# GpSimd's wait for the filled expert slots: ahead of the batch loop, or at the first scatter

## The chip, the cores and the metric

The kernel runs on one core of one Trainium2 chip. The metric is the device time of one execution in microseconds (us), taken as the median of several runs. The profile is one execution of the same program, taken by the hardware profiler. TensorE is PE in its rows (PEld is its weight load), VectorE is DVE, ScalarE is ACT, GpSimd is POOL, SyncE is SP; SPq, ACTq and POOLq are the instructions by which an engine issues DMAs or waits.

## The reference

One layer on x of 16 batches by 128 rows by 256 features: gated cross-attention, then a mixture of 64 experts with a shared feed-forward network beside it. Cut to what matters here:

```python
x = x + tanh(g_xattn[0]) * attention(layernorm(x), ctx_512, ...)
h = layernorm(x).reshape(-1, 256)                     # 2048 rows
scores = softmax(h @ gate_w.T)                        # 64 experts
topk_w, topk_idx = top_k(scores, 6)                   # six experts a row
buf = zeros((64, 384, 256)).at[expert, place].add(h_rows)
y = at each row the weighted sum of its experts' outputs
x = x + tanh(g_ffn[0]) * (y + shared_swiglu(h))
```

A row's place in an expert's buffer is its rank among the rows that chose this expert. Places that no row takes stay empty.

## The kernel before, in words

Each engine has its own program (lines 305, 372, 527, 657 and 974), and they meet only at semaphores, so the order of an engine's work is the order in which its program is written, and a wait holds everything that is written behind it on that engine. The work has four stages.

1. Weights are loaded by SyncE (lines 308 to 326) and fused. In the same queue, behind the last weight, SyncE issues the **fills**: four DMAs (line 332) that write every slot of `xbuf`, 24576 rows of 274 numbers in HBM, with empty rows, and two (line 335) that write zeros into the two result tensors `y2`. The four count up `init_done` to 64, the two `homes_clear` to 32.
2. The **batch loop**: 16 batches, each engine with its own `step(c)`. In step c, TensorE does the attention scores of batches c and c+1, projects the output of batch c-1 (line 779), makes the queries of batch c+1 (line 732) and turns the new rows of batch c-1 (`turn_rows2`, line 797); VectorE does the maxima, the normalising of the probabilities, the residual and second layer norm of batch c-1 (`residual`, lines 1041 to 1045, and `norm2`, line 1051), and the routing of batches c-2 and c-3.
3. GpSimd has a part in each step. `root(c-1)` (lines 440 and 442) turns a variance into a reciprocal root for `norm2`; `place_home(c-1)` (line 429) writes the rows' own numbers; `rows_low(c-2)` (line 448) splits rows; `keys(c+1)` (line 412) and `keys_turned(c+2)` (line 405) lay out the keys of later batches; and `scatter(c-4)` (line 456) writes the routed rows of batch c-4 into their slots of `xbuf`, six indirect DMAs for a batch. The first scatter thus stands at the end of step 4.
4. The experts: SyncE loads the slots of one expert after another from `xbuf`, TensorE does its matmuls, GpSimd adds the results to `y2` with indirect DMAs.

The wait in question is line 484. It stands on GpSimd behind the split of the shared weights (lines 476 to 481) and a wait for the fused output weights (`wo_done`, line 483), and ahead of the loop:

```python
            pool.wait_ge(wo_done, HP)
            pool.wait_ge(init_done, 64)
            for c in range(B):
                step(c)
```

A scatter may not overtake the fills, since an empty row that lands later would wipe out a routed one. Nothing else in GpSimd's first four steps touches `xbuf`. VectorE's `norm2(0)` waits for `rstd2_ready`, which `root(0)` counts up, and TensorE's `turn_rows2(0)` waits for `norm2(0)`.

Of the kernel before, what the change touches and what calls it, by code (L numbers as in the profile page):

```python
# [76 lines left out]
def program(nc, x, ctx_in, gates, consts, wkcq0, wkcq1, wqr0, wqr1, wkr, wq, wkv, wo, gw, shgu, shd, shd2, ew, ew2, out):  # L77
    cols, const_width = const_columns()
    with ExitStack() as stack:
# [11 lines left out]
        def sem(name):  # L91
            return stack.enter_context(nc.semaphore(name))
# [147 lines left out]
        init_done, init_ready = sem("init_done"), sem("init_ready")  # L240
# [50 lines left out]
        def load_values(eng, row, first, last):  # L291

            _, values = nc.values_load_multi_w_load_instructions(
                row[0:1, first:last], (eng.engine,), min_val=0, max_val=16 * (N + 1), skip_runtime_bounds_check_because="no expert has more than N rows")
            return {first + k: value for k, value in enumerate(values)}
# [77 lines left out]
        def _(pool):  # L373
# [74 lines left out]
                pool.tensor_tensor(low, x2T[:, b % 2, :, :], high.bitcast(F32), ALU.subtract).then_inc(x2low_ready, 1)  # L448

            def scatter(b, choices=range(TOPK)):  # L450
                if 0 in choices:
                    pool.wait_ge(home_ready, b + 1)
                    pool.wait_ge(w6_ready, b + 1)
                    pool.wait_ge(slot_ready, b + 1)
                for k in choices:
                    pool.indirect_dma_start(  # L456
                        xbuf, bass.IndirectOffsetOnAxis(ap=slot_row[:, b % NX, k:k + 1], axis=0),
                        xrow[:, b % NX, :], None, bounds_check=SLOTS - 1, oob_is_err=False).then_inc(scattered[b % NX], 16)

            def step(c):  # L460
                if there(c - 1):
                    root(c - 1)
                    place_home(c - 1)
                if there(c - 2):
                    rows_low(c - 2)
                if there(c + 1) and c > 0:
                    keys(c + 1)
                if there(c + 2):
                    keys_turned(c + 2)
                if there(c - 4):  # L470
                    scatter(c - 4)
# [9 lines left out]
            pool.wait_ge(split_step, 6)  # L481

            pool.wait_ge(wo_done, HP)
            pool.wait_ge(init_done, 64)
            for c in range(B):
                step(c)

            scatter(B - 4, range(4))
            root(B - 1)
            place_home(B - 1)  # L490
            scatter(B - 4, range(4, TOPK))
            scatter(B - 3)
            rows_low(B - 2)
# [820 lines left out]
```

## Time and profile before

| what | value |
|---|---|
| median of 3 runs | 752.77 us (752.59 to 752.78) |
| the profiled execution's own time | 747.99 us |
| its span in the trace | 746.2 us |
| TensorE's mean granted clock | 0.962 |
| PE busy | 663.9 us, 89% of the span |
| DVE busy | 450.6 us, 60% |
| ACT busy | 338.5 us, 45% |
| POOL busy | 389.6 us, 52% |

The span begins with the first instruction and ends with the last; the profiled execution takes 1.8 us more than its span. Times of an instruction are counted from the start of the span. A row of the timeline gives the start, the duration, the engine, the line, the operation, output and input, how often it came in a row, and in brackets for how long the engine had been idle just before it and what released it. In the table of waits, "POOL ... <- DMA ..." says which engine and line waited for which. The granted clock is 1.00 at TensorE's higher level (2.4 GHz) and 0.50 at its lower one (1.2 GHz).

### The profile page before, as it was taken

The numbers are of one execution on the slowest core, as the hardware profiler recorded it, in microseconds if no ns is written. First come the engines' busy times: TensorE is split into PE (matmuls) and PEld (weight loads), VectorE is DVE, ScalarE is ACT, GpSimd is POOL, SyncE is SP. The second block draws the span as 40 slices with busy tenths as digits, with TensorE's granted clock in tenths as the row PEclk, the third lists the DMA queues.
The fourth block names the chain that finished last, engine by engine and source line by source line (L and its number), as shares of the span: only waits on it lengthen the run. The fifth ranks groups of instructions, "written<-read, shape, count | busy, mean of one in ns | idle before, by whom it ended". The sixth has DMA issues, their size and how long they took to land.

```text
span 746.2 us, 12536 instructions
## 1 busy us (share of the span) xinstructions
PE 663.9 (89%) x4028; PEld 560.4 (75%) x4028; DVE 450.6 (60%) x1156; ACT 338.5 (45%) x1021; POOL 389.6 (52%) x371
## 2 busy tenths in 40 slices
PE   3997807999999999989989999999999999999930
PEld 1576607888878888867878888888888888888830
DVE  0834704898899899987545555445455545545406
ACT  1145405677667776754214344334444434434320
POOL 3653003245766576667403565656666666565650
PEclk9998968999999999999999999999999999999975
DMA  9999996001111111222455999999999999999759
GB/s 266 420 356 355 353 368 230 1 33 61 46 62 69 54 46 61 77 71 97 137 180 148 238 251 250 238 221 254 225 256 266 267 248 247 244 210 261 167 68 326
DMA packets 89784, 144.19 MB, mean 193 GB/s; under 512 B 8080, under 2 KB 63728, under 8 KB 89328
## 3 DMA queue, kind: packets, MB, share of 16 engines
q1 hardware_dynamic: 62352, 108.58, 44.9%
q0 software_dynamic: 23472, 30.65, 22.0%
q10 hardware_dynamic: 3888, 4.04, 1.6%
q8 instruction: 41, 0.67, 0.4%
q14 instruction: 31, 0.25, 0.1%
HBM read 78.58 MB, written 64.65 MB: 192 GB/s over the span
## 4 chain that ended last, share of the span: by engine, by line
PE 71%; SPq 9%; DMA 8%; DVE 5%; issue 3%; ACT 3%; POOL 2%; POOLq 0%; ACTq 0%
PE SC L926 24%; PE A L947 8%; PE A L946 8%; DMA xbuf<-empty 7%; PE A L732 6%; SPq L332 6%; PE SC L746 6%; PE bank L779 5%; PE bank L847 4%; PE A L767 4%; PE SC L869 3%; PE A L884 2%; DVE qT_low L1021 2%; ACT qT_high L555 2%; POOL xbuf L456 1%
## 5 line engine op out<-in xcount | busy, mean ns | idle before, releaser
L501 POOL DMA_INDIRECT y<-yo_all,home x131 | 202.7, 1547 | 156.5 <-ACT yo_all L636 75.6
L926 PE MATMUL SC<-xnT_all,w_o 128*128 128x256 f32 (+3 forms) x876 | 190.2, 369 | 0.0
L926 PEld LDWEIGHTS SC<-xnT_all,w_o 128*128 128x128 f32 (+1 forms) x876 | 150.9, 187 | 19.7 <-issue 0.3
L636 ACT ACTIVATE yo_all<-A,chosen 128x256 f32<-128x256 f32 x192 | 76.9, 471 | 88.3 <-PE A L947 88.3
L456 POOL DMA_INDIRECT xbuf<-xrow,slot_row x96 | 96.0, 1000 | 27.4 <-issue 26.8
L1237 DVE TENSOR_TENSOR kvT_all<-xnT_all,SC 128x384 f32<-128x384 f32 x64 | 35.5, 554 | 120.7 <-PE SC L926 120.7
L565 ACT ACTIVATE probs<-SC,negmax 128x128 f32<-128x128 f32 x256 | 89.7, 398 | 10.6 <-DVE negmax L1034 10.5
L1175 DVE COPY xnT_all<-bank 128x384 f32<-128x384 f32 x128 | 65.4, 553 | 30.7 <-PE bank L847 30.7
L946 PE MATMUL A<-w_o,kvT_all 128*128 128x256 f32 x274 | 81.6, 379 | 1.4 <-ACT yo_all L636 1.4
L947 PE MATMUL A<-t,qT 128*128 128x256 f32 x274 | 81.6, 379 | 0.0
L646 ACT ACTIVATE xnT_all<-SC 48x384 f32<-48x384 f32 x64 | 30.9, 483 | 79.9 <-PE SC L926 79.9
L565 ACT ACTIVATION_READ_ACCUMULATOR probs<-SC,negmax 128x1 f32 x256 | 61.2, 239 | 0.0
L732 PE MATMUL A<-xnT_all,fused 128*128 128x128 f32 x512 | 59.8, 275 | 0.9 <-DVE fused L1006 0.9
L732 PEld LDWEIGHTS A<-xnT_all,fused 128*128 128x128 f32 x512 | 58.5, 192 | 1.1 <-DVE fused L1006 1.1
L946 PEld LDWEIGHTS A<-w_o,kvT_all 128*128 128x128 f32 x274 | 52.1, 190 | 9.5 <-issue 1.8
L947 PEld LDWEIGHTS A<-t,qT 128*128 128x128 f32 x274 | 52.1, 190 | 7.0
L643 ACT ACTIVATE xnT_all<-SC 128x384 f32<-128x384 f32 x64 | 31.4, 490 | 33.4 <-PE SC L926 29.0
L1034 DVE TENSOR_REDUCE negmax<-SC 128x8 f32<-128x1024 f32 x32 | 39.0, 1217 | 11.5 <-PE SC L746 11.5
L746 PE MATMUL SC<-kv_pair_high,qT_high 128*128 128x256 f32 x128 | 40.0, 312 | 3.3 <-DVE qT_low L1021 2.4
L847 PE MATMUL bank<-cst,fused 128*128 128x128 f32 x274 | 40.4, 273 | 1.7 <-issue 1.7
L847 PEld LDWEIGHTS bank<-cst,fused 128*128 128x128 f32 x274 | 33.9, 141 | 8.1 <-issue 1.9
L1061 DVE TENSOR_TENSOR probs<-probs,rsum 128x1024 f32<-128x1024 f32 x32 | 39.2, 1225 | 1.1
(159 smaller groups left out, 1150.5 us busy)
## 6 DMA issues: line engine op xcount, KB each, us to landing
w_o<-ew SPq DMA_DIRECT2D x64, 496.0 KB, 4.0
xbuf<-empty SPq DMA_DIRECT2D x4, 6576.0 KB, 49.0
fused<-xbuf SPq DMA_DIRECT2D x64, 411.0 KB, 5.9
y<-zrow SPq DMA_DIRECT2D x2, 2432.0 KB, 29.6
t<-ew SPq DMA_DIRECT2D x64, 48.0 KB, 4.7
y<-yo_all,home POOLq DMA_INDIRECT x131, 6.0
x_all<-x SPq DMA_DIRECT2D x4, 512.0 KB, 13.6
w_q<-wq SPq DMA_DIRECT2D x2, 1024.0 KB, 16.9
```

The costliest lines, as they stand in the source:

```text
L332: sp.dma_start(slots_of[:, k * part:(k + 1) * part, :, :], empty[:, :, :].unsqueeze(1).broadcast_to([P, part, FILL, RW])).then_inc(init_do ...
L456: pool.indirect_dma_start(xbuf, bass.IndirectOffsetOnAxis(ap=slot_row[:, b % NX, k:k + 1], axis=0), xrow[:, b % NX, :], None, bounds_check ...
L501: pool.indirect_dma_start(y2[e % 2], bass.IndirectOffsetOnAxis(ap=home[:, e % NS, j:j + 1], axis=0), yo[e % 4][:, j, :], None, compute_op= ...
L565: ins = act.activation(probs[:, g, n * P:(n + 1) * P], SC[g][:, n * P:(n + 1) * P], ACT.Exp, bias=negmax[:, q, h:h + 1], accum_out=sums[:, ...
L636: ins = act.activation(yo[e % 4][:, j, :], yps(j), ACT.Copy, scale=chosen[:, e % NS, 0, j:j + 1])
L732: mm = pe.matmul(A[:, a * P:(a + 1) * P], WA[:, d, a * P:(a + 1) * P], xnT_all[:, d, b * P:(b + 1) * P], start=(d == 0), stop=(d == DCH - 1))
L746: mm = pe.matmul(SC[g][:, 2 * n * P:2 * (n + 1) * P], qT_parts[x][:, g * HH // 2 + n, :], kv_pair_parts[k][:, q, :], start=((k, x) == PART ...
L847: tile = lambda d, j: pe.transpose(xt_ps[d][:, j * P:(j + 1) * P], X[e % 4][:, j, d * P:(d + 1) * P], ident)
L926: mm = pe.matmul(ps[:, lo:hi], w[:, d, a:b], XT[e % 2][:, d, lo:hi], start=(d == 0), stop=(d == DCH - 1))
L946: pe.matmul(yps(j), h0[q][:, j * P:(j + 1) * P], w_e[e % 4][:, DCH * GUW:EW], start=True, stop=False)
L947: return pe.matmul(yps(j), h1[q][:, j * P:(j + 1) * P], w_e2[e % 4], start=False, stop=True)
L1175: dve.tensor_copy(XT[e % 2][:, d, :], xt_ps[d]).then_inc(xt_ready, 1)
```

## The change

The wait for `init_done` is taken from its place ahead of GpSimd's loop and put at the head of `scatter`, for batch 0 alone. No instruction that computes or moves data is added, taken away or put in another order on any engine.

```diff
             def scatter(b, choices=range(TOPK)):
+                if b == 0:
+                    pool.wait_ge(init_done, 64)
                 if 0 in choices:
                     pool.wait_ge(home_ready, b + 1)
                     pool.wait_ge(w6_ready, b + 1)
...
             pool.wait_ge(wo_done, HP)
-            pool.wait_ge(init_done, 64)
             for c in range(B):
                 step(c)
```

On GpSimd, at the start of the loop (the last split of a shared weight, then `keys_turned(2)` of step 0 and `root(0)` of step 1); a row is an instruction with the semaphores that it waits for:

```order
 L434 CAST w_sd_high<-w_sd 96x256 [waits split_step]
 L436 TENSOR_TENSOR w_sd_low<-w_sd,w_sd_high 96x256 [waits split_step]
-L405 TENSOR_TENSOR kv_pair_high<-kvT_high,cst 128x256 [waits init_done,sc_done,wo_done,split_step]
+L405 TENSOR_TENSOR kv_pair_high<-kvT_high,cst 128x256 [waits sc_done,wo_done,split_step]
 L405 TENSOR_TENSOR kv_pair_low<-kvT_low,cst 128x256
 L440 TENSOR_SCALAR veps<-mv 128x1 [waits var2_ready]
```

The instructions stay in place; `init_done` is gone from the first of them, and the other three semaphores stay.

On GpSimd, at the end of step 4 (`keys_turned(6)`, `scatter(0)`) and the start of step 5 (`root(4)`):

```order
 L405 TENSOR_TENSOR kv_pair_high<-kvT_high,cst 128x256 [waits sc_done]
 L405 TENSOR_TENSOR kv_pair_low<-kvT_low,cst 128x256
-L456 DMA xbuf<-xrow,slot_row 24576x274 [waits slot_ready,w6_ready,home_ready]
-L456 DMA xbuf<-xrow,slot_row 24576x274 x5
+L458 DMA xbuf<-xrow,slot_row 24576x274 [waits w6_ready,slot_ready,home_ready,init_done]
+L458 DMA xbuf<-xrow,slot_row 24576x274 x5
 L440 TENSOR_SCALAR veps<-mv 128x1 [waits var2_ready]
 L442 TENSOR_TENSOR rstd<-veps,mhalf 128x1 [waits eps_ready]
```

Here `init_done` joins the three semaphores of the first of six scatters (line 456 has become 458), 29 instructions further down GpSimd's program. No other engine's waits differ.

## Rows read from the trace of the kernel before

**Rows 1.** The page: granted clock in 40 equal slices; the chain's shares by line.

```profile
PEclk9998968999999999999999999999999999999975
...
PE SC L926 24%; PE A L947 8%; PE A L946 8%; DMA xbuf<-empty 7%; PE A L732 6%; SPq L332 6%; PE SC L746 6%; PE bank L779 5%; PE bank L847 4%; PE A L767 4%; PE SC L869 3%; PE A L884 2%; DVE qT_low L1021 2%; ACT qT_high L555 2%; POOL xbuf L456 1%
```

**Rows 2.** The chain that ended last, 60 to 125 us: start, duration, what.

```profile
64.02 48.83 DMA xbuf<-empty
...
113.07 0.62 POOL kv_pair_high L405
...
114.55 0.59 POOL rstd L442
...
115.17 0.42 DVE xrow L1051
...
115.64 0.69 PE bank L797 x2
```

**Rows 3.** The table of waits, 95 to 135 us: us in total, times, longest.

```profile
POOL kv_pair_high L405 <- DMA xbuf<-empty: 49.6, 1, 49.6
...
DVE xrow L1051 <- POOL rstd L442: 21.3, 1, 21.3
PE bank L797 <- DVE xrow L1051: 20.6, 1, 20.6
```

**Rows 4.** The timeline of TensorE, 81 to 136 us, cut to the marks.

```profile
81.00 1.45 PE L724 MATMUL bank<-w_o,w_kv 128*64 128x256 f32 x8 [0.19 <-DVE WO_low L1016]
...
83.43 0.39 PE L746 MATMUL SC<-kv_pair_high,qT_high 128*128 128x256 f32 x1 [0.98 <-DVE WO_low L1016]
...
93.97 1.08 PE L767 MATMUL A<-probsT,kv_now 128*64 128x512 f32 x4 [0.71 <-DVE qT_low L1021]
...
115.98 0.56 PE L746 MATMUL SC<-kv_pair_high,qT_high 128*128 128x256 f32 x1
...
118.48 0.42 PE L746 MATMUL SC<-kv_pair_high,qT_low 128*128 128x256 f32 x1
...
120.53 0.39 PE L746 MATMUL SC<-kv_pair_high,qT_high 128*128 128x256 f32 x1
...
121.93 0.28 PE L746 MATMUL SC<-kv_pair_high,qT_low 128*128 128x256 f32 x1
...
132.08 0.44 PE L797 MATMUL bank<-cst,xrow 128*128 128x128 f32 x2
...
135.31 0.39 PE L746 MATMUL SC<-kv_pair_high,qT_high 128*128 128x256 f32 x1
```

**Rows 5.** The timeline of VectorE and GpSimd, 88 to 161 us, cut likewise.

```profile
88.96 0.18 DVE L1045 BATCH_NORM_AGGREGATE mv<-stats 128x2 f32<-128x6 f32 x1
...
92.60 1.23 DVE L1021 TENSOR_TENSOR qT_low<-A,qT_high 128x1024 fp32r<-128x1024 f32 x1 [1.78 <-ACT qT_high L555]
...
127.14 0.18 DVE L1045 BATCH_NORM_AGGREGATE mv<-stats 128x2 f32<-128x6 f32 x1
...
127.72 0.58 POOL L442 TENSOR_TENSOR rstd<-veps,mhalf 128x1 f32<-128x1 f32 x1
...
160.91 1.23 POOL L456 DMA_INDIRECT xbuf<-xrow,slot_row  x1 [0.18 <-issue]
```

**Rows 6.** The tile of the zero fills: issues in SP's queue, and issue to landing.

```profile
L335 SPq DMA_DIRECT2D y<-zrow x2: 11409/15150/18892, 83.1 to 102.0; - x2
...
DMA to landing us min/median/max: 23.4/29.6/35.9
```

**Rows 7.** Stretches of the loop: us, busy by engine, PEclk, DMA share, GB/s.

```profile
83.00:94.50 11.50, 10.36 (x88) 9.82 (x88) 7.81 (x11) 5.75 (x19) 0.00 (x0) 1.00 1.06 357
...
142.20:157.00 14.80, 14.54 (x117) 12.59 (x115) 13.19 (x31) 10.52 (x42) 3.60 (x8) 1.00 0.00 1
```

**Rows 8.** DMA queues, 83 to 130 us: packets, MB, share.

```profile
q8 instruction: 2, 0.03, 0.3%
```

**Rows 9.** DMA issues by line: KB, us from issue to landing.

```profile
graw<-gates ACTq DMA_DIRECT2D x1, 1.0 KB, 6.2
```

## The prediction

> **What bounds the kernel now.** I read the page first. Its chain of waits gives the fills of the slots 7% of the span and their issue in SP's queue (line 332) another 6%, beside matmuls nearly everywhere else; and the granted clock, 9 tenths or more in most slices, falls to 6 in the sixth slice, between 93 and 112 us [rows 1]. So there is one place early on where TensorE stands still behind a DMA.
>
> The chain in order of time shows which one. The last fill is issued at 64.02 and lands 48.83 us later, at 112.85. At 113.07 GpSimd makes its first key layout, then the reciprocal root at 114.55; at 115.17 VectorE normalises the rows, and at 115.64 TensorE turns them [rows 2]. The table of waits says how long each had stood: GpSimd 49.6 us for the fill, VectorE 21.3 us for GpSimd, TensorE 20.6 us for VectorE [rows 3]. The wait is a relay: GpSimd holds a 0.6 us root back, and with it all the others.
>
> None of what GpSimd does between 113.07 and its first scatter at 160.91 [rows 2, 5] touches a slot. The other semaphores of the held instruction were ready earlier: the last output weights were fused at 81.00 + 1.45 = 82.45 [rows 4].
>
> **The change part by part.** It removes one wait ahead of step 0 and puts the same wait 29 instructions later. No instruction, DMA or byte is added. None of the 29 issues a DMA, so no queue is reordered; SyncE issues the fills as before.
>
> *What goes.* The marks are the first score matmuls of one step and the next. From step 1 to step 2 they lie at 83.43 and 120.53, 37.10 us apart; the next step begins at 135.31, 14.78 us on [rows 4]. The later step is bound by TensorE, which works 14.54 of 14.80 us there [rows 7], so 14.78 is its floor, and step 1 does the same TensorE work less the ranks. Up to its last mark before the hole (line 767 at 93.97) it kept that pace: 93.97 - 83.43 = 10.54 us. The gain is 37.10 - 14.78 = **22.32 us**.
>
> It has two terms. The idle time is 20.6 us [rows 3]. The rest, 1.7 us, is the clock: after the hole TensorE took 120.53 - 115.64 = 4.89 us from line 797 to the next mark, where the next step took 135.31 - 132.08 = 3.23, which is 1.66 less [rows 2, 4]. The matmuls of line 746 began (118.48 - 115.98) / 11 = 0.227 us apart after the hole and (121.93 - 120.53) / 11 = 0.127 in the step behind [rows 4]. Without the hole there is no slow return, if the clock stays up; in the 11.5 us ahead of it, beside full DMAs, it was 1.00 [rows 7].
>
> *What is late next.* The root needs the variance that VectorE gives at 88.96. In the next step 128.30 - 127.14 = 1.16 us go by from that instruction's start to the root's end [rows 5], so the root would be there at about 90.1. VectorE is busy with line 1021 until 92.60 + 1.23 = 93.83 [rows 5], and normalises only then. GpSimd has 3.7 us to spare, so VectorE's order and TensorE's matmuls set the pace, as in later steps. If that cover were gone, each us beyond 3.7 would be one us of the loop.
>
> *What is added.* GpSimd meets the wait at the end of step 4. The first scatter ran at 160.91 [rows 5], 22.32 us earlier is 138.59; the last fill landed at 112.85, so the wait finds the count reached 25.7 us before. Queued behind it are the six scatters and the next step's root, which VectorE and then TensorE wait for; they lose nothing unless the fills land after 138.6. One more semaphore on an instruction that already waits for three has no row. Below, it can cost nothing; above, the gap that a scatter shows with its three is 0.18 us [rows 5], and it lies off TensorE's path. I take zero.
>
> *What moves beside other work.* Two steps of work now run beside the fills, which had the DMA engines to themselves. The zero fills are issued from 83.1 on, the second at 102.0, and land at 102.0 + 23.4 = 125.4 [rows 6], so the scatters still begin 13 us behind the last of them. Engines do not slow beside the fills: in the 11.5 us from 83.0 the DMA share was full (1.06) and TensorE busy 10.36 us at a clock of 1.00 [rows 7]. The code is another matter, since blocks of instructions come by DMA too; in 83 to 130 us one code queue moved 2 packets [rows 8], about one for each of the two steps of work in that time. The row prices no wait for them, since TensorE shows none between 83 and 94.5; so the sum is zero for code by that row, and at most one small transfer's landing for each packet. The nearest row of one behind a busy queue is the 1 KB of gates, 6.2 us to landing [rows 9]; twice that is 12.4 us. I take zero, because the step from 83.43 met just these conditions.
> The Trainium skill ("DMA: Bandwidth & Descriptors", section "Queues, rings and completion order") says that a DMA engine takes turns between the queues that have work for it, a packet at a time. By that rule the code's packets share every engine with the fills, and the sum would lie between 22.3 and 9.9 us; no row here shows one of them late.
>
> *The sum.* 20.6 + 1.7 - 0 = 22.3 us. Against the profiled execution, 747.99 - 22.3 = 725.7 us. The median of the runs is 752.77, 4.78 above the profiled one, and the trace does not say where those lie; I take the gain off the median: **730.5 us**. Everything behind the loop starts 22.3 us earlier and runs as it did, since it waits for scatters, counts and weights that all come after the loop.
>
> **The rivals.**
>
> *Code comes late beside the fills.* For it: the DMA share is full until about 125 us, and two steps of every engine's code now fall there. Against it: the step from 83.43 ran at full pace. One exposed packet costs 6.2 us, 736.7 us; two give 22.3 - 12.4 = 9.9 us of gain, 742.9 us.
>
> *The wait comes back at the first scatter.* If the fills land x us after 138.6, GpSimd holds root(4), VectorE and TensorE for x. The fills would have to be 25.7 us later than they were, over half of the 48.8 us that the last one took; nothing else asks for that bandwidth. A fill 35 us late gives 9 us of loss, 739.8 us; it would be slower than before only beyond 48 us.
>
> *Slower: the clock stays down in the steps beside the fills.* Place: TensorE, steps 2 to 4, from 95 us to the end of the zero fills and a little beyond. Price: at the lower level the matmuls of line 746 are 0.227 / 0.127 = 1.79 times as far apart, so a step with 14.54 us of busy TensorE takes 26.0 + 0.2 = 26.3 us, 11.5 more. It decides from 22.3 / 11.5 = 1.9 steps on; three such steps cost 34.5 us, a loss of 12.2, 765.0 us. For it: the clock was down in the hole and 8 tenths in the slices around 60 and 120 us [rows 1]. Against it: those lie at or behind pauses of TensorE, and with the fills in full flow it was 1.00 from 83.0 to 94.5 [rows 7].
>
> *Nothing moves.* Some other semaphore holds the first key layout to 113 us, and the time stays at 752.8. The fused weights at 82.45 speak against it; the scores that it also waits for are older still.
>
> **How the numbers follow.** The forecast, 730.5, has a chance of 0.86; late code 0.05; the wait at the scatter 0.03; the clock 0.03; nothing 0.03. A measurement here can tell about 0.2%, 1.5 us, from no change. Faster: 0.86 + 0.05 + 0.03 = 0.94; within 0.2%: 0.03; slower: 0.03. Low end: if half of the 4.78 us that the runs have over the profiled execution lies in the fills, the hole is 2.4 us longer in the runs, 728.1, and I put 728. High end: the clock's 1.7 us not regained and half an exposed code packet, 3.1 us, 735.3, and I put 735. Outside lie most of late code and the three small cases, and a few hundredths of the first.
>
> **What would show it.** Right: GpSimd's first key layout of the loop at about 82.5 us, waiting for the fused weights and no longer for the fills; VectorE's line 1051 at about 93.9 and TensorE's line 797 at about 95, with no row of over 2 us between them in the table of waits; score marks at 83.4, 98.2, 113.0; a clock of 1.00 from 95 to 113; fills landing at about 113 and zeros at 125 as before; the first scatter at about 138.6 with no wait for a DMA; a span of about 724. Wrong: a wait for the fills at the first scatter, idle TensorE put down to issue between 95 and 125 us, score marks over 15 us apart, or a gain that a stage behind the loop gives back.

## The result: 721.95 us, 30.7 us less where 22.3 were forecast

| what | before | after |
|---|---|---|
| median of 4 runs each | 752.68 us (751.12 to 752.78) | 721.95 us (721.27 to 724.76) |
| ratio, with its 95% interval | | 0.9603 [0.9574, 0.9633] |
| the profiled execution | 747.99 us | 721.35 us |
| its span | 746.2 us | 719.5 us |
| TensorE's mean granted clock | 0.962 | 0.983 |

The direction is as forecast and the mechanism too, but the time lies below the range (728 to 735). Lines of the changed kernel stand one or two further down: 746 is now 747, 797 is 798, 1051 is 1052, 456 is 458.

The page of the changed kernel, its second line of work and the granted clock in 40 slices, answers to [rows 1]:

```profile
PE 657.4 (91%) x4028; PEld 555.1 (77%) x4028; DVE 450.9 (63%) x1156; ACT 339.0 (47%) x1021; POOL 390.1 (54%) x371
...
PEclk9999999999999999999999999999999999999985
```

The 6 of the sixth slice is gone. TensorE does the same 4028 matmuls in 6.5 us less busy time, since fewer run at the lower level. The chain that ended last, in order of time (start, duration, what), answers to [rows 2]:

```profile
80.27 1.68 PE SC L747 x12
...
95.13 1.61 PE SC L747 x12
...
109.91 1.61 PE SC L747 x12
...
124.69 1.61 PE SC L747 x12
```

No DMA stands in it here; steps follow one another every 14.78 us from step 2 on. The table of waits, 60 to 330 us (us in total, times, longest), answers to [rows 3]:

```profile
POOL xbuf L458 <- issue: 25.1, 88, 0.3
POOL kv_pair_high L405 <- issue: 16.5, 1, 16.5
...
DVE xrow L1052 <- POOL rstd L442: 0.4, 1, 0.4
```

The 21.3 us for which VectorE stood behind GpSimd's root have become 0.4, and no row names the fills. The timelines of GpSimd and of TensorE, cut to the places of [rows 4, 5]:

```profile
79.43 0.62 POOL L405 TENSOR_TENSOR kv_pair_high<-kvT_high,cst 128x256 fp32r<-128x256 f32 x1 [16.53 <-issue]
...
86.40 0.58 POOL L442 TENSOR_TENSOR rstd<-veps,mhalf 128x1 f32<-128x1 f32 x1
...
135.45 1.23 POOL L458 DMA_INDIRECT xbuf<-xrow,slot_row  x1 [0.18 <-issue]
```

```profile
65.42 1.09 PE L754 MATMUL SC<-cst,probs 128*128 128x128 f32 x8 [0.76 <-DVE probs L1062]
68.22 1.09 PE L754 MATMUL SC<-cst,probs 128*128 128x128 f32 x8 [1.70 <-DVE probs L1062]
...
77.84 1.44 PE L725 MATMUL bank<-w_o,w_kv 128*64 128x256 f32 x8 [0.19 <-DVE WO_low L1017]
...
80.27 0.39 PE L747 MATMUL SC<-kv_pair_high,qT_high 128*128 128x256 f32 x1 [0.99 <-DVE WO_low L1017]
...
91.81 0.44 PE L798 MATMUL bank<-cst,xrow 128*128 128x128 f32 x2
...
95.06 0.39 PE L747 MATMUL SC<-kv_pair_high,qT_high 128*128 128x256 f32 x1
```

GpSimd's first key layout comes 0.15 us after the last output weights are fused (77.84 + 1.44 = 79.28), though the table calls its release "issue". The root is done at 86.98, long before TensorE's line 798 at 91.81. The first scatter waits 0.18 us, the gap that it had before. The windows (us, busy by engine, PEclk, DMA share, GB/s) answer to [rows 7], and the stretch of 35 us behind shows the steps beside the fills:

```profile
80.30:95.06 14.76, 14.05 (x111) 12.10 (x111) 9.04 (x13) 6.40 (x21) 3.27 (x7) 1.00 1.06 348
95.06:130.00 34.94, 33.97 (x272) 30.08 (x271) 28.49 (x61) 26.18 (x107) 7.17 (x14) 1.00 0.98 335
```

TensorE works 33.97 of 34.94 us at full clock beside a full DMA share. The DMA view, 83 to 130 us, answers to [rows 8] and adds the fill that was in flight:

```profile
q8 instruction: 4, 0.07, 0.6%
q14 instruction: 2, 0.02, 0.1%
...
xbuf<-empty SPq DMA_DIRECT2D x1, 6576.0 KB, 50.5
```

Last, the tiles of the fills and of the zero fills in SyncE's queue (issue: shortest, median, longest ns, first and last start), for [rows 6]:

```profile
L332 SPq DMA_DIRECT2D xbuf<-empty x4: 1828/20405/24755, 18.8 to 66.1; - x4
```

```profile
L335 SPq DMA_DIRECT2D y<-zrow x2: 11165/15354/19542, 86.3 to 105.9; - x2
...
DMA to landing us min/median/max: 23.1/29.7/36.3
```

The last fill landed at 66.1 + 50.5 = 116.6 and the last zeros at 105.9 + 23.1 = 129.0, each 3.6 to 3.8 us later than in the profile before [rows 2, 6].

**Where the 30.7 us came from.** The two profiled executions are 747.99 - 721.35 = 26.6 us apart. Their marks tell where: step 1's first scores come 83.43 - 80.27 = 3.16 us earlier, the step behind takes 37.10 - 14.79 = 22.31 us less, the start of the experts gives 1.81 more (it lay in part at the lower clock before), and the last stretch gives about 0.6 back. The other 4.1 us lie between profile and runs: the kernel before took 752.68 - 747.99 = 4.69 us more in the runs than in its profile, the changed one only 721.95 - 721.35 = 0.60. So the term of 22.3 was met in the profile to 0.01 us, and still it was not what the change is worth. Of the rest, 2.6 of the 3.16 us and the 1.81 at the experts are spells at the lower clock that came in one of the two executions and not in the other; further profiles below have such spells with the change and without it.

### The profile page after: what moved, and what is told of

The parts are those of the page before. It is cut to its first block, busy times and chain, and to the rows that moved or that the text cites. A ratio compares the mean times of both kernels' runs of the same rounds, so it can differ in the third digit from the quotient of the medians.

```text
span 719.5 us, 12536 instructions
## 1 busy us (share of the span) xinstructions
PE 657.4 (91%) x4028; PEld 555.1 (77%) x4028; DVE 450.9 (63%) x1156; ACT 339.0 (47%) x1021; POOL 390.1 (54%) x371
## 4 chain that ended last, share of the span: by engine, by line
PE 82%; DVE 6%; ACT 4%; DMA 3%; issue 2%; POOL 1%; SPq 0%; POOLq 0%; ACTq 0%
PE SC L927 24%; PE A L948 8%; PE A L947 8%; PE A L733 8%; PE SC L747 6%; PE bank L780 6%; PE A L768 5%; PE bank L848 4%; PE SC L870 4%; DVE qT_low L1022 3%; PE A L885 2%; ACT qT_high L556 2%; ACT probs L566 2%; PE bank L669 1%; PE bank L670 1%
## 5 line engine op out<-in xcount | busy, mean ns | idle before, releaser
L440 POOL TENSOR_SCALAR veps<-mv 128x1 f32<-128x1 f32 x16 | 3.7, 233 | 76.6 <-DVE mv L1046 76.6
## 6 DMA issues: line engine op xcount, KB each, us to landing
y<-zrow SPq DMA_DIRECT2D x2, 2432.0 KB, 29.7
```

## The experiments

The ratio after each name is to the kernel before on the same chip, which took 748.18 us there (first four runs), 747.94 (next four), 747.62 (next three), 748.19 and 752.03 (the last two).

**c_before and c_after: both kernels again, unchanged.** Which chip the first comparison ran on is not known.

> The kernel before, unchanged, profiled once more and timed again. Measured so far: 752.68 us before, 721.95 after, a gain of 30.7 where the hole between the score marks of step 1 and step 2 explains 22.3. Theory A (the hole plus clock spells): the hole is 37.1 us long as before, within 1 us, and the other 8 us are stretches outside it in which TensorE has the lower clock, in step 0 (2.6 us in the first profile) and at the start of the experts (1.8 us), with some more of them in the timed runs; the time is 752 to 753 and the profile's granted clock is below 1.00 in stretches that neither hold the hole nor stand behind it. Rival B (a longer hole): in most executions the fills land later than in the first profile; marks of step 1 and 2 lie 41 to 45 us apart, and the clock elsewhere is 1.00.

> The changed kernel once more. 722 us within 2. Theory A: score marks 14.78 us apart from step 1 on; what its executions differ by (721.3 to 724.8 so far) is again stretches of lower clock, in step 0 or at the start of the experts, 1.8 to 2.6 us each. Rival B: the differences lie in when the loads and fills land.

c_before 746.97 us, 0.9987 [0.9973, 1.0001]; c_after 723.45 us, 0.9673 [0.9646, 0.9699]: a gain of 24.7 us. No account named ahead of these runs held as it stood. TensorE's timeline of c_before shows why:

```profile
80.53 0.39 PE L746 MATMUL SC<-kv_pair_high,qT_high 128*128 128x256 f32 x1 [0.98 <-DVE WO_low L1016]
...
115.21 0.69 PE L797 MATMUL bank<-cst,xrow 128*128 128x128 f32 x2 [23.06 <-DVE xrow L1051]
...
120.01 0.39 PE L746 MATMUL SC<-kv_pair_high,qT_high 128*128 128x256 f32 x1
```

Step 1 begins 2.90 us earlier than in the first profile (80.53 and 83.43), yet step 2 begins only 0.52 earlier (120.01 and 120.53): the idle time grew from 20.6 us to 23.06. Its chain has the last fill at these times:

```profile
64.43 47.99 DMA xbuf<-empty
```

It lands at 112.42, and line 797 follows 2.79 us behind; in the first profile these were 112.85 and 2.79 [rows 2]. This gave a new theory, the **anchor**: step 2 is tied to the landing of the last fill, whatever lies ahead of it. Whoever makes step 1 earlier only makes the hole longer, and a fill that lands later makes the whole kernel longer. Its rival is that the hole is a pause of fixed length behind step 1.

**e_wait2: the wait at the head of step 2.** If the relay through the root is the mechanism, then a wait that stands ahead of the root of step 2 alone loses one step less than the wait of the kernel before. The edit is shown against the changed kernel.

```diff
             def scatter(b, choices=range(TOPK)):
-                if b == 0:
-                    pool.wait_ge(init_done, 64)
...
             for c in range(B):
+                if c == 2:
+                    pool.wait_ge(init_done, 64)
                 step(c)
```

> The wait stands ahead of step 2 and not at the first scatter: steps 0 and 1 of GpSimd go free, root(1) is held until the fills land. Relay theory: the root of step 2 was ready to start at 102.0 us in the changed kernel and now starts at the landing of the last fill, 113 to 115 us; VectorE normalises about 1 us later and TensorE, which was due at line 798 at 106.8, turns the rows at 114.5 to 117: a hole of 8 to 10 us in step 2, plus up to 1.7 of slow clock, 730 to 734 us. If the gain came from GpSimd's key layouts of steps 0 and 1 and not from the root, the time stays at 722 us. If the place of the wait is all or nothing, it goes back to 752.

730.97 us, 0.9768 [0.974, 0.9796], inside what was expected. Its table of waits:

```profile
POOL veps L440 <- DMA xbuf<-empty: 22.4, 1, 22.4
...
DVE xrow L1052 <- POOL rstd L442: 7.5, 2, 7.1
...
PE bank L798 <- DVE xrow L1052: 6.3, 1, 6.3
```

The same three engines stand in the same order, root, norm, turned rows. GpSimd waits 22.4 us, and TensorE only for the 6.3 by which the landing passes the time when it had need of the rows.

**e_fill6: the fills last longer.** Two more fills of the same size go into an HBM tensor that nobody reads, ahead of the four, and the first scatter waits for all six. This looks for the point from which the wait at the scatter costs.

```diff
+        xspare = nc.dram_tensor("xspare", (SLOTS // 2, RW), F32).ap()
...
+            for k in range(2):
+                sp.dma_start(spare_of[:, k * part:(k + 1) * part, :, :],
+                             empty[:, :, :].unsqueeze(1).broadcast_to([P, part, FILL, RW])).then_inc(init_done, 16)
...
-                    pool.wait_ge(init_done, 64)
+                    pool.wait_ge(init_done, 96)
```

> Two more fills of the same size, into a spare tensor that nothing reads, are issued ahead of the four; the first scatter waits for all six. A fill's issue took 18 to 19 us, so the last one lands some 37 us later, at 150 to 153 us, past the 135.5 at which the first scatter ran. Theory of the first scatter's margin: GpSimd stands at line 463 for about 15 to 17 us, the six scatters end 7.7 us later at 158 to 161, and root(4) starts then and not at 146.3; with its spare 3.7 us TensorE loses 8 to 11 us, plus up to 1.7 of slow clock: 730 to 735 us. If that wait has no power over the loop (its margin is larger than it looks), 722. If scatters beside the zero fills are slow, which now land at about 166, each scatter's row is over 1.3 us long and the time is over 735.

739.24 us, 0.988 [0.9853, 0.9907]: 4 us above the range expected. The wait came, and more behind it than was counted:

```profile
POOL xbuf L463 <- DMA xbuf<-empty: 18.5, 1, 18.5
DVE xrow L1057 <- DMA xbuf<-xrow,slot_row: 16.5, 1, 16.5
...
PE bank L803 <- DVE xrow L1057: 15.8, 1, 15.8
```

GpSimd's timeline of the same kernel:

```profile
153.68 1.23 POOL L463 DMA_INDIRECT xbuf<-xrow,slot_row  x1 [18.46 <-DMA xbuf<-empty]
...
160.34 0.97 POOL L463 DMA_INDIRECT xbuf<-xrow,slot_row  x1 [0.30 <-issue]
...
161.70 0.57 POOL L447 TENSOR_TENSOR rstd<-veps,mhalf 128x1 f32<-128x1 f32 x1
...
166.27 0.25 POOL L434 TENSOR_SCALAR xrow<-cst 128x6 f32<-128x6 f32 x1 [4.00 <-DMA xbuf<-xrow,slot_row]
```

A late fill holds not the root alone. The root was done at 162.27, but `norm2(4)` writes into the row buffer that the scatters of batch 0 read, so VectorE had to wait until the last of them, issued at 160.34, had landed: 5.85 us by the chain, beside zero fills still in flight. The six scatters of batch 0 landed after 5.2 to 7.1 us; in c_after the first seven land after a median of 2.5 us. The cost over c_after is 739.24 - 723.45 = 15.8 us by the medians and 737.7 - 720.3 = 17.4 by the profiled executions; TensorE's idle time ahead of line 803 is 15.78 of it, and behind it TensorE starts at a granted clock of 0.56 (166 to 170 us).

**p_before and p_after: the landing moved alone.** A quarter of a fill (1.64 MB) goes into a spare tensor ahead of the four, in both kernels; the wait counts it too.

```diff
+        xspare = nc.dram_tensor("xspare", (SLOTS // 16, RW), F32).ap()
...
+            sp.dma_start(xspare.rearrange("(p t f) w -> p t f w", p=P, f=FILL),
+                         empty[:, :, :].unsqueeze(1).broadcast_to([P, part // 4, FILL, RW])).then_inc(init_done, 16)
...
-            pool.wait_ge(init_done, 64)
+            pool.wait_ge(init_done, 80)
```

> The kernel before, with a quarter of a fill more (1.64 MB into a spare tensor, ahead of the four), which its wait takes in: at the 357 GB/s of the fills the last fill lands 4.6 us later. Anchor theory (step 2 of the loop begins 7.7 us after the last fill lands, whatever went before): the whole kernel is 4.6 us longer, 752 to 753 us where the kernel before has 748; the gain of the change over it is then about 29 us, as in the first comparison. Rival (a late fill is met by work that moves up): under 2 us longer.

> The changed kernel with the same quarter of a fill. Anchor theory: nothing waits for the fills until 135 us, and they land at about 117 us; the time is the changed kernel's, 722 to 724 us. Rival (the fills' length is paid for either way, by slower work beside them): 726 to 728.

p_before 752.89 us, 1.0063 [1.004, 1.0085]; p_after 723.52 us, 0.9662 [0.9636, 0.9689]. The same 1.64 MB cost the kernel before 4.95 us, with a landing 3.5 to 4.2 us later in its one profile than in the profiles of the kernel before at 112.42 to 113.18; and p_after stands within 0.1 us of c_after (723.45) and 1.3 above c_after2 (722.23, below), both on other chips. The chain of p_before and its TensorE:

```profile
67.66 48.98 DMA xbuf<-empty
```

```profile
119.44 0.69 PE L800 MATMUL bank<-cst,xrow 128*128 128x128 f32 x2 [25.14 <-DVE xrow L1054]
```

The landing is at 116.64, 2.80 us ahead of the turned rows again.

**d_before and d_after: step 0 made longer.** 52 transposes that nobody reads run at the end of TensorE's step 0 and take 5.83 us in d_after's chain.

```diff
                 if c == 0:
+                    for k in range(52):
+                        pe.transpose(M[:, 0:P], const["tri"], ident)
                     fuse_out()
```

> The kernel before, with 52 more transposes of a constant at the end of TensorE's step 0, into a bank that is free there and is written anew behind it: 52 times 0.117 us, 6.1 us. Anchor theory: the first step reaches its stop 6 us later and waits 6 us less; step 2 begins where it did, 7.7 us after the last fill; the time is that of the kernel before, 747 to 749 us, and the time between the score marks of step 1 and step 2 is 31 to 34 us and not 37. The reading of my prediction (the hole is a fixed 22.3 us that stands behind step 1): 6 us longer, 753 to 755.

> The changed kernel with the same 52 transposes. Anchor theory: no stop takes them in, so the whole kernel is 6.1 us longer, 728 to 731 us. If TensorE's step 0 had slack of its own ahead of step 1, less.

d_before 746.58 us, 0.9986 [0.9969, 1.0002]: not longer at all. TensorE's pause shrank to 15.7 us and the turned rows came where they always do, at 115.41:

```profile
115.41 0.69 PE L797 MATMUL bank<-cst,xrow 128*128 128x128 f32 x2 [15.74 <-DVE xrow L1053]
```

d_after took 727.4 us, 0.9718 [0.9699, 0.9738]: 3.9 us more than p_after, where 6.1 were expected. That the same transposes cost one kernel nothing and the other something tells the anchor from a fixed pause. The size is short only behind the loop. The first scores of step 1 in d_after and then in p_after:

```profile
88.19 0.38 PE L747 MATMUL SC<-kv_pair_high,qT_high 128*128 128x256 f32 x1 [0.98 <-DVE WO_low L1019]
```

```profile
82.00 0.39 PE L750 MATMUL SC<-kv_pair_high,qT_high 128*128 128x256 f32 x1 [0.98 <-DVE WO_low L1020]
```

That is 6.19 us, as expected, and TensorE's matmuls stay 6.2 us apart up to the start of the experts. There p_after ran in part at the lower clock (0.89 from 360 to 375 us) and d_after did not (1.00), which gives back 2.1 us; the last stretch gives back 1.0, and the spans of the two executions lie 726.5 - 723.4 = 3.1 us apart. That the medians' 3.9 has the same reason is likely and not shown.

**c_before2, c_after2 and k_after: a third chip, and the pauses filled.** The two kernels were run again, and beside them a version that fills TensorE's two short pauses, in step 0 and ahead of the first expert, with transposes that nobody reads.

```diff
+                if c == 0:
+                    for k in range(12):
+                        pe.transpose(M[:, 0:P], const["tri"], ident)
                 if there(c):
                     turn_probs(c, 1)
...
             pe.wait_ge(hs_ready, 3 * N // SG)
+            for k in range(14):
+                pe.transpose(SC[1][:, SG:SG + P], const["tri"], ident)
             pe.wait_ge(shout_ready, N // SG)
```

> The kernel before, unchanged, in another job. So far 747 to 748 us where the first comparison had 752.7. Anchor theory: whatever the time is, TensorE's line 797 of step 1 begins 2.8 us behind the landing of the last fill, and the time follows that landing: 748 us with a landing at 112.4 to 112.9 us, and 752.7 only with one near 117. Rival: a time of 752 with a landing at 113, the rest of it being lower clock elsewhere.

> The changed kernel, unchanged, in the same job: 721 to 725 us wherever the fills land. Its runs differ by stretches of lower clock in step 0 (about 2 us) and at the start of the experts (1.8 us).

> The changed kernel with transposes of a constant in two pauses of TensorE: 12 in step 0 between the two halves of the probabilities (a pause of 1.7 us), 14 ahead of the first expert (a pause of 1.7 us), both into banks that are free there. Clock theory: the pauses are filled, the clock stays at its higher level in step 0 and at the start of the experts, and the runs lie at 720 to 722.5 us and closer together, up to 2 us below the changed kernel's median. Rival: the lower clock comes from elsewhere, and the time is the changed kernel's with the same spread, or up to 1 us above it where the transposes delay what they stand ahead of.

c_before2 748.63 us, 1.0006 [0.9989, 1.0023], landing at 113.18 and line 797 at 115.97; c_after2 722.23 us, 0.9661 [0.9646, 0.9676], a gain of 25.4 us; k_after 719.71 us (719.43 to 720.81), 0.9628 [0.9615, 0.964], a little better than expected and the shortest time of all. Its step 0 on TensorE, with the fillers at line 829:

```profile
66.52 1.47 PE L829 MATMUL bank<-cst 128*128 128x128 f32 x12
...
68.38 1.09 PE L754 MATMUL SC<-cst,probs 128*128 128x128 f32 x8 [0.39 <-DVE probs L1067]
```

The pause of 1.70 us is down to 0.39. At the start of the experts, the window of c_after2 and then that of k_after:

```profile
365.00:400.00 35.00, 35.00 (x179) 30.41 (x179) 18.46 (x56) 14.03 (x32) 15.56 (x10) 0.97 0.75 185
```

```profile
365.00:400.00 35.00, 35.00 (x184) 30.69 (x183) 18.73 (x57) 14.22 (x33) 16.81 (x11) 1.00 0.80 199
```

TensorE is busy throughout in both, and k_after gets five more matmuls into the stretch at the full clock. The two profiles differ by 1.5 us (720.5 and 719.0), and the first profile of the changed kernel, which had no spell at the lower clock in either place, by 0.5 (719.5); the medians by 2.5, which is 0.35%, and the intervals of the two ratios do not overlap.

**c_before3 and c_before4: the kernel before on two more chips.** One question was left: where the 752 us of the first comparison came from.

> The kernel before, unchanged, in one more job. Three jobs gave medians of 747.6 to 748.2 us, where the first comparison had 752.7. If this job gives 748 again, that number stays a property of the first comparison. If it gives over 751, the anchor theory expects the last fill to land 3 us or more after 112.9 us and line 797 of step 1 to begin 2.8 us behind it; its rival expects a landing at 113 and lower clock elsewhere.

> The kernel before, unchanged, in a fifth job, as the one before it: a median of 747 to 749 us leaves the 752.7 of the first comparison as its own; one over 751 shows in its profile whether the last fill lands later (anchor theory) or the clock is lower elsewhere (rival).

c_before3 took 747.62 us, 0.9998 [0.9986, 1.001], with the landing at 112.60: the same picture as on three chips before it. c_before4 took 751.78, 0.9996 [0.998, 1.0012], on a chip where the kernel before takes 752.03: about the time of the first comparison. Its profiled execution is the longest of its twelve (755.05 us) and has the longest hole:

```profile
POOL kv_pair_high L405 <- DMA xbuf<-empty: 56.5, 1, 56.5
...
DVE xrow L1051 <- POOL rstd L442: 31.0, 1, 31.0
PE bank L797 <- DVE xrow L1051: 30.2, 1, 30.2
```

The landing is at 119.00 and line 797 at 121.79, once more 2.79 us on. The window from 45 to 83 us, when nothing but fills moves in bulk, for c_before, c_before4 and the changed kernel's first profile in this order:

```profile
45.00:83.00 38.00, 29.81 (x224) 22.22 (x223) 20.73 (x35) 16.98 (x61) 14.99 (x17) 1.00 1.06 357
```

```profile
45.00:83.00 38.00, 29.80 (x226) 22.41 (x226) 20.96 (x35) 16.67 (x61) 14.59 (x16) 1.00 1.06 318
```

```profile
45.00:83.00 38.00, 29.80 (x225) 22.28 (x224) 20.76 (x34) 16.88 (x61) 15.95 (x19) 1.00 1.06 330
```

TensorE does the same work at the same clock in all three; the last column differs. In that execution the same fills move at 318 GB/s and not at 357, and the step behind the hole starts 126.36 - 120.01 = 6.35 us later, of the 7.8 us by which the spans differ (753.2 and 745.4).

## Why the prediction was right in its mechanism and short in its size

**What held, step by step.** GpSimd's key layout is released by the fused weights; the root is over 3.5 us ahead of VectorE's free moment (done at 86.98, line 1022 done at 90.66); VectorE and TensorE set the pace; score marks lie 14.78 us apart from step 2 on; the first scatter finds the fills landed (116.6, it runs at 135.45); the clock is 1.00 beside the fills. Late code was priced at nothing, with a bound of 12.4 us. Six packets of the two instruction queues came between 83 and 130 us beside a full DMA share, and TensorE was idle for 0.97 of the 34.94 us from 95 on. The Trainium skill's rule of turns ("DMA: Bandwidth & Descriptors", section "Queues, rings and completion order") may hold at the queues; none of its price reached an engine here. Of the rivals, none occurred.

**The step that failed** is the first term and what was done with it: "The gain is 37.10 - 14.78 = **22.32 us**", and "I take the gain off the median". Both treat the hole as a piece of fixed length that is cut out behind step 1. It is not: its end is the landing of the last fill plus 2.79 to 2.81 us, in all seven profiles of kernels whose wait stands ahead of the loop, with landings from 112.42 to 119.00. Its start is whatever step 1 allows. The score marks that were named as a sign, 83.4, 98.2 and 113.0, came at 80.27, 95.06 and 109.84: the right distance, from another start. So the gain is the time at which step 2 starts behind the landing, less the time at which it can start without it, and two things that the sum left out lie in that difference.

*First, the loss that the hole had swallowed.* In the profile before, TensorE ran step 0 in part at its lower level. The windows of that execution show it, and the rows of TensorE beside them where it begins:

```profile
68.80:74.90 6.10, 6.10 (x23) 4.16 (x24) 1.05 (x1) 1.25 (x2) 0.00 (x0) 0.50 1.06 349
```

```profile
65.98 1.09 PE L753 MATMUL SC<-cst,probs 128*128 128x128 f32 x8 [0.76 <-DVE probs L1061]
68.77 1.97 PE L753 MATMUL SC<-cst,probs 128*128 128x128 f32 x8 [1.70 <-DVE probs L1061]
```

Up to 68 us the changed kernel is 0.55 us ahead (68.22 and 68.77); then the same eight matmuls take 1.97 us at 1.2 GHz where they took 1.09, and at the next step the lead is 3.16. So the spell cost 3.16 - 0.55 = 2.6 us ahead of step 1, and it cost the kernel before nothing, because the hole took it up. Measured between step 2 of one and step 2 of the other, the change is worth 120.53 - 95.06 = 25.47 us in those two profiles. On the two chips where both kernels ran beside each other it measured 24.7 and 25.4. That the changed kernel's profile had no such spell is luck, since it can have one: p_after meets it at the same place,

```profile
68.76 1.97 PE L757 MATMUL SC<-cst,probs 128*128 128x128 f32 x8 [1.70 <-DVE probs L1065]
```

and its step 1 begins at 82.00, its step 2 at 96.78, 1.7 us behind the changed kernel's.

*Second, the runs over the profile.* The prediction noted that the median lay 4.78 us above the profiled execution and that the trace does not say where, gave half of it to the fills at the low end, and took none for the forecast. By the anchor all of it may lie there, and what lies there goes. This is shown for one execution on one chip (c_before4, 6.35 us in the hole; it ran 3.3 us over the median of its runs) and for one kernel (p_before: landing at 116.64, 752.89 us, and 29.4 us to p_after, for which the later landing cost nothing). For the first comparison it is only consistent: no profile of the kernel before was taken beside those runs, but the changed kernel's own profile there has the fills at 330 GB/s and landed at 116.6. Had the kernel before met that landing, step 2's mark would have come 7.68 us behind it (as in 120.53 - 112.85), at 124.3, and the gain would be 29.2 us, of the 30.7 measured.

From release to release, the trace of the kernel before alone gives 120.53 - (83.43 + 14.78) = 22.32 us again, because its step 1 began behind the spell. What the sum lacked is that step 1 can begin earlier: 2.6 us without the spell (a size that only the changed kernel's profile gives), and up to 4.8 if the runs' excess lies in the fills. That is 22.3 to 29.7 us of gain, 723.1 to 730.5 us. The measured 721.95 lies 1.1 us below even this; the 1.81 us at the experts' start, which the sum could not know of, could cover it; for the runs that is not shown.

**What stays open:** why the fills of one execution move at 318 GB/s and those of others at 330 to 361, and whether it is the chip that decides; whether the first comparison ran on such a chip; why step 0 and the experts' start fall to the lower clock in some executions and not in others; and the changed kernel has no run on record on the chip of c_before4, where the anchor gives 126.36 - 95.06 = 31.3 us.

## What to carry to other kernels

A stop that a DMA releases has its end fixed in time and its start not. Price its removal from that release to the time at which the rest would be ready without it; look ahead of it for losses that it hides; and ask whether the difference between the profiled execution and the median is that DMA's landing. Put a wait at the first instruction that needs it, on an engine with an in-order program above all, and count the margin together with what must follow the wait (in e_fill6 six scatters and their landing, not the wait alone).

## What the runs showed of the hardware that was not expected

The same fills ran at 357 GB/s in an execution on one chip and at 318 on another, with equal programs, clocks and DMA shares. On one chip, too, it differs by the execution: from 45 to 83 us it was 346, 357 and 339 GB/s (c_before2, c_after2, k_after). The Trainium skill ("DMA: Bandwidth & Descriptors", section "Specifications") gives a limit of about 358 GB/s of HBM for a core. These rates lie under it, and the 361 GB/s of the same stretch in e_fill6 a little over it.

After a pause of TensorE of 1.70 us the clock is at 1.2 GHz in some executions (6.10 us of it in the profile before, eight matmuls in 1.97 us in p_after) and not in others (c_before, the changed kernel), at the same place of the same work. The Trainium skill ("TensorE: Matmul & The Clock Gate", section "Part 1: The HAM clock gate") says that one kernel can spend different numbers of matmuls at the lower clock from run to run. These traces agree, and show it in the middle of a kernel. With fillers at two such pauses (k_after) the median was 2.5 us lower.

Scatters that land after 2.5 us (median of the first seven in c_after) took 5.2 to 7.1 us in e_fill6, beside zero fills in flight.
